# A recommender tower on one core: buffer clears spread out, a new order of the last two tiles, quads copied in runs of four

## What was changed

The two clears (the padding of `embT` and all of `pairs`) are cut in four pieces each and stand between the one-hot steps of VectorE. The warm-up matmuls are split, four ahead of the id products and nine behind, and 16 more stand after `q21`. The order of steps is new: `q23` ahead of tile 0's first layer, `q30` to `q33` placed around the layers of tiles 0 to 2, `b2` behind gram 3 and ahead of the last tile's first layer, `c2` behind its second layer. ScalarE's relu of tile 2 stands in the middle of its pair copies of tile 3. A quad's copy walks its four slots innermost, so it writes runs of four elements, and the quads that VectorE copies are named. The first layer's weights are loaded in four parts during the last one-hot steps; the second layer's load waits for the first gram.

```diff
--- before.py
+++ after.py
@@ -9,6 +9,7 @@
 
 
 from contextlib import ExitStack
+from functools import partial
 
 import concourse.bass as bass
 from concourse import mybir
@@ -39,7 +40,8 @@
 IDBS = 3
 SPLITS = 3
 AHEAD = 2
-WARM = 13
+WARM = (4, 9)
+FILL = 16
 ONEHOT_TABLES = [f for f in range(NTAB) if VOCAB[f] == TROWS][:ONEHOT]
 GATHER_TABLES = [f for f in range(NTAB) if f not in ONEHOT_TABLES]
 
@@ -109,19 +111,23 @@
 
 ORDER = """
     o0 o1 q00 o2 q01 o3 q02 o4 r0 q03 o5 q10 o6 q11 o7 q12 o8 q13 o9
-    q20 g0 q21 q22 g1 a00 a01 a02 a03 q23 g2 b0 a10 a11 a12 a13 c0 q30 q31 b1
-    q32 q33 g3 a20 a21 a22 a23 c1 b2 c2
+    q20 g0 q21 f0 q22 g1 q23 a00 a01 a02 a03 g2 q30 q31 b0 a10 a11 a12 a13 q32 c0 b1
+    a20 q33 a21 c1 g3 a22 a23 b2 z1 z2 c2
 """
 
 
 def plan():
 
     steps = []
-    names = {"o": "onehot", "r": "bottom", "q": "quad", "g": "gram", "a": "layer1", "b": "layer2", "c": "layer3"}
+    names = {"o": "onehot", "r": "bottom", "q": "quad", "g": "gram", "a": "layer1", "b": "layer2", "c": "layer3", "f": "fill"}
+    ends = {"z1": "last_layer1", "z2": "last_layer2"}
     for word in ORDER.split():
+        if word in ends:
+            steps.append((ends[word], LAST, 0))
+            continue
         step = names[word[0]]
         steps.append((step, 0, int(word[1:])) if step == "onehot" else (step, int(word[1]), int(word[2:] or 0)))
-    return steps + [("last_layer1", LAST, 0), ("last_layer2", LAST, 0), ("last_layer3", LAST, 0)]
+    return steps + [("last_layer3", LAST, 0)]
 
 
 STEPS = plan()
@@ -132,7 +138,8 @@
 FIRST_FILL = max(n for n, (step, t, i) in enumerate(TURNS) if step == "onehot" or t == 0) + 1
 BANK = [(n + TURN_BANKS) % (TURN_BANKS + GRAM_BANKS) if n < FIRST_FILL else n % TURN_BANKS for n in range(len(TURNS))]
 BEFORE = [max((m for m in range(n) if BANK[m] == BANK[n]), default=None) for n in range(len(TURNS))]
-BY_DVE = [n >= FIRST_FILL and n % 2 == 0 for n in range(len(TURNS))]
+QUADS_BY_DVE = ("q20", "q22", "q30", "q32", "q33")
+BY_DVE = [step == "quad" and f"q{t}{i}" in QUADS_BY_DVE for step, t, i in TURNS]
 
 
 DVE_SAMPLES, ACT_SAMPLES = (0, 1), (2, 3)
@@ -285,10 +292,12 @@
                 load_table(sp, k)
                 if k == RAWS - 1:
                     sp.dma_start(bot[:], bottom.rearrange("(p t) d -> p t d", t=TILES)).then_inc(s_bottom, 16)
-            sp.wait_ge(s_turn, turn("onehot", 0, ONEHOT - 1))
-            sp.dma_start(w1p[:], w1_pairs).then_inc(s_w1, 16)
+            for c in range(PAIR_CHUNKS):
+                sp.wait_ge(s_turn, turn("onehot", 0, ONEHOT - PAIR_CHUNKS + c) + 1)
+                sp.dma_start(w1p[:, c], w1_pairs[:, c]).then_inc(s_w1, 16)
             sp.dma_start(w1b[:], w1_bottom).then_inc(s_w1, 16)
             sp.dma_start(b1s[:], b1).then_inc(s_w1, 16)
+            sp.wait_ge(s_gram, 1)
             sp.dma_start(w2s[:], w2.rearrange("(k p) n -> p k n", p=P)).then_inc(s_w2, 16)
             sp.dma_start(b2s[:], b2).then_inc(s_w2, 16)
             sp.dma_start(w3s[:], w3).then_inc(s_w2, 16)
@@ -367,7 +376,7 @@
             def gram(t):
                 wait_turns(pe, max(last_turn(t), FIRST_FILL - 1))
                 if t == 0:
-                    pe.wait_ge(s_pad, 1)
+                    pe.wait_ge(s_pad, TILES)
                 else:
                     pe.wait_ge(s_pairD, moved(DVE_SAMPLES, t))
                     pe.wait_ge(s_pairA, moved(ACT_SAMPLES, t))
@@ -394,7 +403,7 @@
             def layer1(t, n):
                 if n == 0:
                     if t == 0:
-                        pe.wait_ge(s_w1, 48)
+                        pe.wait_ge(s_w1, 16 * (PAIR_CHUNKS + 2))
                     pe.wait_ge(s_pairD, moved(DVE_SAMPLES, t + 1))
                     pe.wait_ge(s_pairA, moved(ACT_SAMPLES, t + 1))
                     if t:
@@ -425,9 +434,12 @@
                 last.then_inc(s_ymm, 1)
 
 
+            def fill(bank, times):
+                for _ in range(times):
+                    nc.tensor.matmul(bank.rearrange("p n b -> p (n b)"), zeros[:, 0:P], zeros[:], start=True, stop=True)
+
             pe.wait_ge(s_zeros, 1)
-            for _ in range(WARM):
-                nc.tensor.matmul(h1_ps[:, :, :].rearrange("p n b -> p (n b)"), zeros[:, 0:P], zeros[:], start=True, stop=True)
+            fill(work_ps[:, 0], WARM[0])
 
             def spread_ids(k):
                 if k >= 2:
@@ -438,6 +450,7 @@
             pe.wait_ge(s_idval, 1)
             for k in range(AHEAD):
                 spread_ids(k)
+            fill(work_ps[:, 0], WARM[1])
             pe.wait_ge(s_ident, 1)
             for step, t, i in STEPS:
                 if step == "bottom":
@@ -450,6 +463,8 @@
                     turn_quad(turn(step, t, i), t, i)
                 if step == "gram":
                     gram(t)
+                if step == "fill":
+                    fill(h2_ps[:, :, :], FILL)
                 if step == "layer1":
                     layer1(t, i)
                 if step == "layer2":
@@ -483,8 +498,8 @@
         def move_turned(copy, n, step, t, i, done):
             if step == "quad":
                 slots = quad_slots(i)
-                src = work_ps[:, BANK[n], 0:len(slots), :]
-                dst = embT[:, t * P:(t + 1) * P, slots[0]:slots[-1] + 1].rearrange("p b s -> p s b")
+                src = work_ps[:, BANK[n], 0:len(slots), :].rearrange("p s b -> p b s")
+                dst = embT[:, t * P:(t + 1) * P, slots[0]:slots[-1] + 1]
             else:
                 src = work_ps[:, BANK[n], :, :].rearrange("p a b -> p (a b)")
                 if step == "onehot":
@@ -496,10 +511,12 @@
                     dst = embT[:, :, 0]
             copy(dst, src).then_inc(done, 1)
 
-        def move_pairs(eng, copy, t, samples, done):
+        def move_pairs(eng, copy, t, samples, done, between=None):
 
             before = moved(samples, t)
             for n, (quadrant, rows, block, under) in enumerate(PLACED):
+                if between and n == len(PLACED) // 2:
+                    between()
                 cols = min(COLS, NF - block * COLS)
                 for k, s in enumerate(samples):
                     if under is not None:
@@ -542,13 +559,15 @@
             low_parts(0)
             low_parts(0, 1)
             one_hot(0, 2, CHUNKS // 2)
-            nc.vector.memset(embT[:, :, NF:SLOT], 0.0).then_inc(s_pad, 1)
-            nc.vector.memset(pairs[:], 0.0).then_inc(s_clear, 1)
             for step, t, i in STEPS:
                 if step == "onehot" and i + 1 < ONEHOT:
                     one_hot(i + 1, 0, 1)
                     low_parts(i + 1)
                     one_hot(i + 1, 1, CHUNKS // 2)
+                    if 2 <= i < 2 + TILES:
+                        nc.vector.memset(embT[:, (i - 2) * P:(i - 1) * P, NF:SLOT], 0.0).then_inc(s_pad, 1)
+                    if 4 <= i < 4 + PAIR_CHUNKS:
+                        nc.vector.memset(pairs[:, i - 4, :], 0.0).then_inc(s_clear, 1)
                 if step in ("bottom", "onehot", "quad"):
                     n = turn(step, t, i)
                     if BY_DVE[n]:
@@ -556,7 +575,7 @@
                         move_turned(nc.vector.tensor_copy, n, step, t, i, s_turnD)
                 if step == "gram":
                     if t == 0:
-                        dve.wait_ge(s_clear, 1)
+                        dve.wait_ge(s_clear, PAIR_CHUNKS)
                     dve.wait_ge(s_gram, t + 1)
                     move_pairs(dve, nc.vector.tensor_copy, t, DVE_SAMPLES, s_pairD)
                 if step == "last_layer1":
@@ -598,6 +617,12 @@
                 nc.scalar.copy(split_chunks(hi[:, k % SPLITS], k, step),
                                split_chunks(raw[:, k % RAWS], k, step)).then_inc(s_hi, 1)
 
+            def relu1(t):
+                act.wait_ge(s_h1mm, t + 1)
+                for n in range(N1):
+                    nc.scalar.activation(h1[:, t % 2, n, :], h1_ps[:, n, :], ACT.Relu,
+                                         bias=b1s[:, n:n + 1]).then_inc(s_h1, 1)
+
             less(0)
             high_parts(0)
             high_parts(0, 1)
@@ -615,14 +640,11 @@
                         move_turned(nc.scalar.copy, n, step, t, i, s_turnA)
                 if step == "gram":
                     if t == 0:
-                        act.wait_ge(s_clear, 1)
+                        act.wait_ge(s_clear, PAIR_CHUNKS)
                     act.wait_ge(s_gram, t + 1)
-                    move_pairs(act, nc.scalar.copy, t, ACT_SAMPLES, s_pairA)
-                if step == "layer1" and i == N1 - 1:
-                    act.wait_ge(s_h1mm, t + 1)
-                    for n in range(N1):
-                        nc.scalar.activation(h1[:, t % 2, n, :], h1_ps[:, n, :], ACT.Relu,
-                                             bias=b1s[:, n:n + 1]).then_inc(s_h1, 1)
+                    move_pairs(act, nc.scalar.copy, t, ACT_SAMPLES, s_pairA, partial(relu1, t - 1) if t == LAST else None)
+                if step == "layer1" and i == N1 - 1 and t < LAST - 1:
```

(1 more changed line is left out.)

## The computation

```python
emb = stack([tbl_f[ids[:, f]] for f in range(26)], axis=1)      # 512 x 26 x 128, fp32
all_emb = concatenate([bottom_output[:, None, :], emb], axis=1)  # 512 x 27 x 128
gram = einsum('bfd,bgd->bfg', all_emb, all_emb)
z = gram[:, _TRIU_I, _TRIU_J]                                    # 351 pairs of a sample
h = concatenate([z, bottom_output], axis=1)                      # 512 x 479
h = maximum(h @ W_top1 + b_top1, 0)                              # 479 -> 512
h = maximum(h @ W_top2 + b_top2, 0)                              # 512 -> 256
y = h @ W_top3                                                   # 256 -> 1
```

## Baseline

| | |
|---|---|
| time, median of 3 runs | 126.18 us (125.2 to 127.85) |
| profiled execution, its own time | 125.89 us |
| its span | 124.1 us |
| TensorE busy (matmul) | 101.9 us, 82% |
| VectorE, ScalarE, GpSimd busy | 72.7, 71.8, 69.0 us |
| chain of waits by engine | PE 70%, DVE 18%, ACT 8%, issue 3% |

### One profiled run, no edit

How to read it: one execution, slowest core, us unless ns; L and a number is a source line. 1 busy time by engine, 2 the same in 40 slices (tenths; PEclk the granted TensorE clock), 3 DMA queues, 4 the chain that set the end, 5 groups by cost and what they waited for, 6 DMA issues and landing times.

```text
span 124.1 us, 2519 instructions
## 1 busy us (share of the span) xinstructions
PE 101.9 (82%) x1003; PEld 84.2 (68%) x1003; DVE 72.7 (59%) x144; ACT 71.8 (58%) x161; POOL 69.0 (56%) x71
## 2 busy tenths in 40 slices
PE   6919429999999999999792299957999969937992
PEld 2308127777787787888691199947998878926990
DVE  4068899777975977995008831892583423850112
ACT  4096920479788997756508911990599513982111
POOL 3887897788887788888787878787810000000000
PEclk9999985999999999999999657999999999999999
DMA  2699977627357111114992212121200000000000
GB/s 60 174 259 239 246 168 207 194 73 209 103 155 207 45 59 40 33 42 119 349 284 62 63 42 67 44 63 48 62 22 0 0 5 5 0 0 0 5 0 1
DMA packets 5561, 11.65 MB, mean 94 GB/s; under 512 B 1994, under 2 KB 3006, under 8 KB 5422
## 3 DMA queue, kind: packets, MB, share of 16 engines
q1 hardware_dynamic: 3482, 7.28, 20.8%
q0 software_dynamic: 2048, 4.20, 12.3%
q10 hardware_dynamic: 20, 0.02, 0.1%
HBM read 11.49 MB, written 0.00 MB: 93 GB/s over the span
## 4 chain that ended last, share of the span: by engine, by line
PE 70%; DVE 18%; ACT 8%; issue 3%; DVEq 0%
PE work_ps L359 16%; PE work_ps L361 15%; PE work_ps L379 14%; DVE pairs L510 9%; PE h_ps L416 5%; PE work_ps L347 4%; ACT pairs L510 4%; PE h_ps L430 4%; PE work_ps L390 3%; PE h_ps L390 3%; PE h_ps L435 2%; DVE embT L545 2%; DVE embT L497 2%; DVE pick L527 2%; DVE pairs L546 1%
## 5 line engine op out<-in xcount | busy, mean ns | idle before, releaser
L314 POOL DMA_INDIRECT emb<-in_tbl,idx x64 | 68.1, 1065 | 20.8 <-issue 18.9
L359 PE MATMUL work_ps<-pick,hi 125*128 125x512 f32 x80 | 33.3, 417 | 5.7 <-DVE lo L532 5.7
L510 DVE COPY pairs<-work_ps 27x128 f32<-27x128 f32 (+7 forms) x80 | 22.3, 279 | 22.7 <-PE work_ps L379 20.4
L527 DVE TENSOR_SCALAR pick<-idb,rowid 125x1024 fp32r<-125x1024 f32 x40 | 28.8, 759 | 10.5 <-PE work_ps L361 6.0
L497 ACT COPY embT<-work_ps 128x512 f32<-128x512 f32 x23 | 23.7, 1114 | 15.2 <-PE work_ps L361 15.2
L361 PE MATMUL work_ps<-pick,lo 125*128 125x512 f32 x80 | 32.1, 402 | 0.0
L510 ACT COPY pairs<-work_ps 27x128 f32<-27x128 f32 (+7 forms) x80 | 20.5, 256 | 19.0 <-PE work_ps L379 17.1
L359 PEld LDWEIGHTS work_ps<-pick,hi 125*128 125x128 f32 x80 | 15.7, 196 | 10.9 <-DVE lo L532 6.3
L379 PE MATMUL work_ps<-embT 128*59 128x54 f32 x512 | 16.9, 233 | 6.8 <-DVE embT L497 3.4
L379 PEld LDWEIGHTS work_ps<-embT 128*59 128x59 f32 x512 | 16.3, 149 | 7.8 <-DVE embT L497 3.8
L361 PEld LDWEIGHTS work_ps<-pick,lo 125*128 125x128 f32 x80 | 15.6, 195 | 3.0
(11 more groups left out here) (41 smaller groups left out, 56.1 us busy)
## 6 DMA issues: line engine op xcount, KB each, us to landing
raw<-in_tbl SPq DMA_DIRECT2D x9, 448.0 KB
emb<-in_tbl,idx POOLq DMA_INDIRECT x64, 2.9
w1p<-in_w_pairs SPq DMA_DIRECT2D x1, 1024.0 KB
w2s<-in_w SPq DMA_DIRECT2D x1, 512.0 KB
raw<-in_tbl SPq DMA_DIRECT2D x9, 52.0 KB
raw<-in_tbl SPq DMA_DIRECT2D x2, 224.0 KB
bot<-in_bottom SPq DMA_DIRECT2D x1, 256.0 KB, 9.3
w1b<-in_w_bottom SPq DMA_DIRECT2D x1, 256.0 KB
```

What stands on the lines that cost most here:

```text
L314: pool.indirect_dma_start(emb[:, t % 2, slot - FIRST_GATHERED, :], None, tables[f], bass.IndirectOffsetOnAxis(ap=idx[:, t, f:f + 1], axis= ...
L359: nc.tensor.matmul(acc, hi[:, k % SPLITS, chunk, :], pick[:, c, half, :], start=(c + half == 0), stop=False)
L510: copy(dst.rearrange("p g (k m) -> p g k m", k=BANKS), src.rearrange("p k m g -> p g k m")).then_inc(done, 1)
L527: nc.vector.tensor_scalar(pick[:, c], idb[:, k % IDBS], rowid[:, c:c + 1], None, ALU.is_equal).then_inc(s_pick, 1)
```

## On the chip

Change in run time: -8.6%.

The changed kernel takes 115.35 us (median of 4 executions, 115.21 to 116.95) against 126.52 us of the kernel before in the same comparison. The ratio is 0.914, with a 95% interval of 0.9062 to 0.9218: 11.2 us less by the medians.

A forecast was written before the change was run, and what follows sets the result against it. TensorE sets the order, held up by VectorE at the start, then indirect gathers, then pair copies at the end. Gains of 4.3 + 3.6 + 0.3 = 8.2 us off 126.2 give 118.0 us, range 114.5 to 121.5.

The forecast's parts named there:

- start: Second one-hot table: clears moved into gaps let TensorE start it at 12.6 to 13.7, not 17.82; about 4 us plus 1.5.
- tail: After gram 3: second layer under the pair copies, last first layer 6.8 us behind gram 3, not 10.4; 3.6 us.
- what the gathers leave of the start: Before gram 3: tile 2's third quad holds gram 1 to near 68; gram 3 near 96.3 against 100.20; together 4.3 us.
- hides behind the same data wait: Kernel start: the shorter warm-up falls within the second table's cast waiting for data until 10.28; no gain counted.
- gap: At gram 3: it loses 0.5 us of gap, counted within the 4.3 us.
- The clock in gram 1: Gram 1: the fill keeps the clock, so it takes about 3.7 us and not 5.66.
- The strongest way to no gain: Grams 1 and 2: TensorE waits at quads, clock falls to 0.5 (2 us each); with half the tail gain, about 124.5 us.
- Quad copies in runs of four: Quad copies: each may fall from 1.05 us to less; 0.3 us counted.

## Looking back

### Why the prediction held, and where its sum was off

The prediction was 118.0 us with a range of 114.5 to 121.5; 115.35 was measured. The direction, the mechanisms of start, clock and tail, and the range were right. The gain was put at 8.2 us and is 10.9 to 11.2 us. The term that was mis-sized is the one for what the gathers leave of the start: put at 4.3 us, it is 5.6 us in the changed kernel's trace and about 7.2 in its other executions.

- **Main cause: the start.** The second one-hot table had to wait for VectorE to clear two buffers (2.19 and 1.76 us), TensorE idled for 4.11 us and then ran at a granted clock of 0.59. The prediction gave 4 us plus 1.5 us for the clock and the second table's start at 12.6 to 13.7; it starts at 12.70, and the first gram (gram 0) starts 6.1 us earlier (61.44 to 55.35). With the clears alone put back in one block the changed kernel took 120.4 us, 5.1 us more.
- **Spreading the clears is not the whole gain of the start.** Gram 0 starts at 61.44 in the kernel before, at 58.70 with the clears spread alone (123.55 us against 126.08), at 60.60 with all of the change but the clears, at 55.35 with all of it. The prediction said that the shorter first warm-up "hides behind the same data wait". The traces speak against it: spread clears expose the first table, and with the old warm-up it started at 9.86 us, ran at 0.55 of the clock, and let the second one start at 16.73 only. With four warm-up matmuls ahead of the id products and nine behind them TensorE is busy up to 8.08 us, and the first table runs at full clock from 8.43 (at full clock too in the five other profiles with this warm-up). The warm-up was not changed on its own. The Trainium skill, "TensorE: Matmul & The Clock Gate", section "What's actually happening", says that the default state is throttled and activity releases it; the traces agree, with 0.55 after the idle stretch and 1.00 after the busy one. It isn't so each time: in the profile of the kernel before, the same stretch ran at 1.00 behind the old warm-up.
- **The gathers, the mis-sized step.** The prediction let the third quad of tile 2 hold gram 1 at about 68 and so gram 3 at 96.3, because its rows had landed at 68.39 before and GpSimd issues a gather per 1.25 us whatever TensorE does; so it kept only 4.3 us of start, clock and gap (its own parts, 3.9 and 0.5, make 4.4). That landing time was no fixed floor. The last gather of that quad was issued at 64.32 us before and at 62.10 in the changed kernel, and at 64.70 with the clears put back in one block: the gathers come earlier with the start. With the fill left out the rows were there at 64.52, and VectorE's pair copies of gram 0, which last 6.2 us and for which gram 1 also waits, ended at 65.04: the two limits nearly coincide. With half of the gathers of tiles 2 and 3 left out gram 1 still could not start before 64.7, and the time fell by only 0.3 us (114.97). Gram 3 starts at 95.10 in the changed kernel's trace and about 1.6 us earlier in its other executions. That gram 1 of that trace starts at 67.29, near the 68 forecast, is luck: the rows did not hold it there but the fill matmuls, which ran at the low clock. Whether the weights of the first layer, loaded in parts and earlier, also help the rows to land was not tried.
- **The clock in gram 1.** Predicted: the 16 fill matmuls keep it up, 5.66 to 3.7 us. It took 3.68. Without the fill, gram 1 took 4.96 us and the kernel took 116.5 us, 1.2 us more. It doesn't hold the clock each time: with a wait of 1.79 us behind the fill gram 1 once took 5.24 us. The strongest way to no gain (TensorE waits for rows and its clock falls in grams 1 and 2) shows in part: in the changed kernel's trace the clock fell in a wait of 2.13 us ahead of the fill, the fill took 5.09 us instead of 3.40, and the time was 116.95 us.
- **The tail.** Predicted 3.6 us: second layer under the pair copies, the last first layer 6.8 us behind gram 3's end. It starts 6.9 us behind it, against 10.4 before. With order and relu put back the kernel took 120.7 us, 5.4 us more: in its trace TensorE idles 4.41 us, and the second layer then ran at 0.50 of the clock, 3.78 us instead of 2.05.
- **Quad copies in runs of four.** Predicted 0.3 us. A copy falls from 1.05 to 0.72 us, and one of them stands on the path, by the traces; the times of the kernel with the old copies (115.54 to 119.74 us) scatter too much to show it. The Trainium skill, "Vector Engine (DVE) Microarchitecture Reference", section "5.2 Measured stream behaviour on trn2", says of VectorE and SBUF that a port keeps its full rate only if consecutive elements come in runs of at least two adjacent words that start on an 8-byte boundary, and that hopping at each element costs time on whichever port does it. For the written side the traces agree in direction (0.72 us in runs of four against 1.05 for single elements), though the runs here start on odd words (slots 11, 15, 19 and 23 of 4 bytes each). For the side that is read, PSUM here, they show no such cost as would make up for it: it now hops at each element, and the copy is the faster one.

The single costs, 5.1, 5.4 and 1.2 us, add up to 11.7 us, a little more than the 10.9 to 11.2 gained. Open is how much the new order between gram 2 and gram 3 gives for itself: that stretch is 1.9 us longer, because half of tile 2's first layer and tile 1's third layer, which stood behind gram 3, now stand in it.

### What to carry to other kernels

A wait at the start costs its length plus the time at half clock after it, so remove the wait and keep TensorE busy up to its first real product; at gram 0 the first alone gave 2.7 us here, and the whole change 6.1. Before a landing time is carried over from an old trace as a floor, ask what set the time of its issue and whether the change moves that too: here it came 2.2 us earlier. And where several terms look like limits (gathers, buffer release), compute anew the start that each allows and take the latest: here the pair copies, done 6.2 us after gram 0, nearly hid the gathers.

### What the hardware showed unexpectedly

A copy of 128x512 fp32 from PSUM took 0.71 us on ScalarE as on VectorE when it wrote four adjacent elements at a time, although it then read the source with a hop of 512 bytes at each element, and 1.0 to 1.1 us when it read adjacent elements and wrote single ones 128 bytes apart. The same 16 fill matmuls behave in two ways: 3.40 us right behind gram 0, 5.09 after 2.13 us of waiting, at a granted clock of 0.57. And the issue of a gather by GpSimd, 0.95 us in the second half of the kernel, took 2.56 us beside the second clear of VectorE (2.57 with the clears put back in one block; at most 1.90 in the six profiles without such a block).
